# A transformer block on one core: the counted loops of four stages written out

**Profiler page.** One profiled execution on the slowest core, in us unless ns is written; L12 is line 12 of the kernel. 1 busy time (PEld: TensorE's weight loads), 2 busy tenths in 40 slices (PEclk: granted clock), 3 DMA queues, 4 the chain that ended last, 5 costly groups with the idle time before them and its releaser, 6 DMA issues. The chain is left out here.

```text
span 3189.5 us, 57742 instructions
## 1 busy us (share of the span) xinstructions
PE 2930.0 (92%) x20896; PEld 2052.0 (64%) x20896; DVE 2261.5 (71%) x3172; ACT 1445.4 (45%) x2420; POOL 765.8 (24%) x833
## 2 busy tenths in 40 slices
PE   8969999999999998599699999999999995999998
PEld 4633333333333333255488888888888885999998
DVE  7977776777767774288678887788887883555554
ACT  4534766767667677000122233232332322565564
POOL 4530212121212122244222222222222220010111
PEclk9977999999999999565799999999999998999999
DMA  6783545454536360466534433344333344555663
GB/s 211 267 220 64 90 78 91 77 91 79 90 68 100 69 101 21 148 193 183 178 75 121 94 92 89 87 98 111 93 88 86 87 120 155 210 201 203 211 212 107
DMA packets 364918, 395.53 MB, mean 124 GB/s; under 512 B 19537, under 2 KB 316882, under 8 KB 354258
## 3 DMA queue, kind: packets, MB, share of 16 engines
q1 hardware_dynamic: 364754, 393.15, 48.5%
HBM read 224.01 MB, written 168.30 MB: 123 GB/s over the span
## 5 line engine op out<-in xcount | busy, mean ns | idle before, releaser
L637 DVE TENSOR_REDUCE att_mx<-att_row_ps 128x1 f32<-128x1024 f32 (+7 forms) x768 | 710.6, 955 | 280.3 <-PE att_row_ps L703 268.2
L599 ACT ACTIVATE att_probs<-att_col_ps 128x512 f32<-128x512 f32 (+3 forms) x1536 | 675.2, 492 | 352.1 <-PE att_col_ps L725 339.9
L1231 PE MATMUL disp_ring<-moe_phi,moe_xfT 128*128 (+1 forms) x4096 | 487.5, 278 | 31.8 <-ACT disp_kept L1194 27.0
L1231 PEld LDWEIGHTS disp_ring<-moe_phi,moe_xfT 128*128 128x128 f32 x4096 | 480.7, 194 | 51.2 <-ACT disp_kept L1194 35.0
L700 PE MATMUL att_row_ps<-att_k,att_q 96*128 96x512 bf16 (+3 forms) x1536 | 459.9, 343 | 54.1 <-DMA att_k<-parts 25.1
L725 PE MATMUL att_col_ps<-att_q,att_k 99*128 99x512 bf16 (+3 forms) x1536 | 455.9, 336 | 40.7 <-ACT att_probs L599 20.5
L1218 POOL TENSOR_TENSOR disp_probs<-disp_probs,disp_inverse 128x1024 f32<-128x1024 f32 x128 | 301.1, 2352 | 797.4 <-DVE disp_inverse L1147 797.4
L1245 PE MATMUL disp_slots_ps<-disp_xf,disp_probs 128*128 128x256 f32 x2048 | 466.6, 381 | 5.9 <-POOL disp_probs L1218 5.9
L1199 ACT ACTIVATE disp_probs<-disp_probs 128x1024 f32<-128x1024 f32 x128 | 135.3, 1057 | 741.9 <-DVE disp_probs L1131 741.9
L1245 PEld LDWEIGHTS disp_slots_ps<-disp_xf,disp_probs 128*128 128x128 f32 x2048 | 381.8, 191 | 54.1 <-POOL disp_probs L1218 6.9
L725 PEld LDWEIGHTS att_col_ps<-att_q,att_k 99*128 99x128 bf16 x1536 | 142.6, 98 | 359.3 <-issue 250.0
(11 more groups left out here) (114 smaller groups left out, 3856.1 us busy)
## 6 DMA issues: line engine op xcount, KB each, us to landing
logits<-disp_kept SPq DMA_DIRECT2D x128, 512.0 KB, 5.1
comb_rows<-logits SPq DMA_DIRECT2D x64, 1024.0 KB, 5.2
parts<-qkv_parts SPq DMA_DIRECT2D x64, 384.0 KB, 2.8
att_q<-parts SPq DMA_DIRECT2D x192, 128.0 KB, 5.0
att_k<-parts SPq DMA_DIRECT2D x192, 128.0 KB, 7.6
v_ones<-qkv_v_ones SPq DMA_DIRECT2D x16, 1024.0 KB, 5.5
att_v<-v_ones SPq DMA_DIRECT2D x32, 512.0 KB, 10.3
att_T<-att_o_sb SPq DMA_DIRECT2D x32, 512.0 KB, 3.2
```

Of the source, the lines that this page charges most:

```text
L599: ins = act.activation(probs[i][:, h, 0:width], col_ps[slot][:, 0:width], ACT.Exp, scale=float(HD) ** -0.5)
L637: ins = dve.tensor_reduce(dst, src, AX.X, ALU.max)
L1231: ins = pe.matmul(ring[slot][:, b, :], xfT[:, e, b * S + t * P:b * S + (t + 1) * P], phi_sb[:, e, bass.ds(c * P, P)], start=(e == 0), stop ...
```

**Starting point.**

| | before |
|---|---|
| time, median of 3 runs | 3194.29 us (3191.57 to 3195.72) |
| profiled execution: its own time | 3191.3 us |
| profiled execution: span | 3189.5 us |
| TensorE (PE) busy | 2930.0 us, 92% |
| VectorE (DVE) busy | 2261.5 us, 71% |
| ScalarE (ACT) busy | 1445.4 us, 45% |
| GpSimd (POOL) busy | 765.8 us, 24% |
| instructions in the profile | 57742 |

**Task.**

```python
# x: (8, 1024, 256); 16 heads of 16; 64 experts with 32 slots each
h = layernorm(x)
q, k, v = split(h @ W_packed + b_packed)                   # projection
a = softmax(causal(q k^T / 4)) v                           # attention
x = x + layernorm(a @ W_out + b_out)                       # closing stage
f = layernorm(x)
logits   = einsum('bmd,dnp->bmnp', f, phi)                 # dispatch
dispatch = softmax(logits, axis=0)                         # over the batch
slots = einsum('bmd,bmnp->bnpd', f, dispatch)
y = einsum('bnpd,nde->bnpe', slots, W) + b                 # experts
combine = softmax(logits over (n, p))                      # combine
x = x + layernorm(einsum('bnpd,bmnp->bmd', y, combine))
```

**Patch.** The loops of projection, closing stage, dispatch and combine become Python loops, so that every pass is written out with constants. GpSimd's loop in combine and ScalarE's in the closing stage are written directly in their streams and stay loops, as does attention's.

```diff
-    for j in range(per):
-        body(j, j, 0)
-    with eng.Fori(1, total // per - 1) as i:
-        for j in range(per):
-            body(per * i + j, j, i)
+    for u in range(total - per):
+        body(u, u % per, u // per)
     for j in range(per + extra):
         body(total - per + j, j, total // per - 1)
...
         def chunk_loop(eng, body, last):
-            body(0, False)
-            with eng.Fori(1, CHUNKS) as c:
-                body(c, True)
+            for c in range(CHUNKS):
+                body(c, c > 0)
             last()
...
-                body(0, False)
-                with pool.Fori(1, CHUNKS) as c:
-                    body(c, True)
+                for c in range(CHUNKS):
+                    body(c, c > 0)
...
         def batches(eng, body):
-            for j in range(2):
-                body(j, j)
-            with eng.Fori(1, B // 2 - 1) as i:
-                for j in range(2):
-                    body(2 * i + j, j)
-            for j in range(2):
-                body(B - 2 + j, j)
+            for b in range(B):
+                body(b, b % 2)
```

**After the run.** Change in run time: -0.27%.

| | before | with the change |
|---|---|---|
| time, median of 10 runs | 3193.89 us (3190.45 to 3198.59) | 3184.98 us (3182.18 to 3190.30) |
| profiled execution: its own time | 3191.3 us | 3187.28 us |
| profiled execution: span | 3189.5 us | 3185.6 us |
| TensorE busy | 2930.0 us | 2926.2 us |
| instructions in the profile | 57742 | 54948 |

The time is 0.9973 of before, with a 95% interval of 0.9963 to 0.9983: about 8.9 us faster. The two profiled executions lie only 4 us apart, since single executions scatter by some 4 us either way; what moved must be read from single rows.

What follows compares the result with a forecast made beforehand. It took TensorE to set the pace in the touched stages; dispatch giving back an estimated 2 us, projection and combine about nothing, made 3192 us, with a range of 3182 to 3205 us.

Steps and rivals of the forecast that it cites:

- a loop's cost must show as idle time: Looped stages: register sums for wait counts and addresses, and the jump back, must show as idle time on the engine.
- next to none is left: TensorE's idle time to give back: none in projection's 60.00 us, at most 23.8 us in 920 us of dispatch.
- one interval of 3.75 us: Combine, turn to turn: 3.74 us written out, 3.75 us looped, so constants save about 0.01 us apiece.
- about nothing: Combine: constants save about 0.01 us per turn; the prediction said projection and combine give back about nothing.
- 2 us from dispatch: Dispatch: 0.1 to 0.2 us given back in each of 15 passes, an estimate of 2 us.
- the chain behind TensorE's short waits: Dispatch: chain from logits through DVE to ACT's copy, said mainly to explain TensorE's idle time, at most 23.8 us.
- the shift of the clock that was feared for the range: Closing stage, granted clock 0.56: small shifts could move the clock and so the stage by some us either way.
- the way to a slower kernel: Dispatch: fetching longer code stalls an engine about 1 us per 14 added chunks, some 3207 us; slower by over 0.2%: chance 0.20.

**Why the prediction was right in the range and wrong in the cause.**

**The main cause.** The kernel became 8.9 us faster (3193.89 to 3184.98 us) because combine's loop no longer jumps back. Before the change, at the one jump between its two passes, TensorE stood idle for 4.41 us and then ran about 3 us at a granted clock of 0.51, 5.93 us lost in the trace. The other 3 us of the 8.9 stand in no row that was read; the 95% interval of the gain runs from 5.4 to 11.8 us, so chance can account for them. With combine alone written out the kernel took 3185.48 us where the kernel before, in 26 runs, took 3192.52, 7.0 us less; with everything but combine written out it took 3191.74 us, no measurable gain. With two jumps in combine instead of one it took 3200.14 us, with two idle stretches of 4.64 and 4.23 us.

**What the jump waits for.** A pass of combine's loop had 2048 recorded matmuls and weight loads on TensorE, a pass of dispatch 1056, and dispatch jumped back 14 times with no such stretch. When a pass of dispatch was made two chunks long, 2112 of them, each of its six jumps showed one, and the kernel took 3207.71 us, 15 us more. So a jump back costs where the pass is long.

The wait goes with code that has to be brought again. From 1770 to 2570 us, in the middle of dispatch, the queue that brings TensorE's instructions moved no packet in the kernel before, whose loop repeated a pass of one chunk; it moved 62 packets with passes of two chunks, whose code had all run once by then, and 50 with every chunk written out. That this queue, q8 in the page, is TensorE's is inferred from its pace: in 120 us of combine it brought 8 packets while TensorE ran 16 tiles, about one pass of 2048. In combine's one gap a packet of code came in the 4.41 us in which TensorE stood idle, as one did in each of attention's six waits and in both gaps of the kernel with two jumps in combine. The profile names no releaser for the wait, so that it ended with this fetch is the reading that fits these rows, and no row by itself.

The Trainium skill, page "Runtime: NRT & Kernel Launch", section "Instruction fetch mechanics", states that a taken branch whose target is not in the current window of two pages waits for a fetch of the target, and gives TensorE room for 2048 instructions. The traces agree that a long jump back fetches and waits. On the size the two figures of that section differ, as it puts 256 instructions into a block of 16 KiB, and the measurement decides: a pass of 1056, a little over four such blocks, jumped back 14 times without a wait, so the window of TensorE is here more than two blocks. The room of 2048 fits the passes of 2048 and 2112, which waited, but not attention: its pass has 1800 recorded matmuls and weight loads (7200 matmuls over 8 batches, with a weight load each) and 140 recorded instructions of other kinds, and it waits at each of its six jumps. The limit thus lies between a pass of 1056 and one of attention's length, and no run here says where.

**The prediction's steps.** It said that a loop's cost must show as idle time and that next to none is left. The first half holds for 4.41 us of the 5.93 lost at the jump; the rest was a slower clock, under which TensorE counts as busy. The second half is the step that failed. It was read from stretches of projection and dispatch and from one interval of 3.75 us inside a pass of combine, which says what registers cost but not what the jump costs. The jump lies between two passes, in an interval of 9.68 us that was not looked at, while the waits of the kernel before already held the row: 4.4 us for issue, once, on combine's products.

It expected "about nothing" from combine; with combine alone written out the kernel was 7.0 us faster. It expected 2 us from dispatch, through constants on the chain behind TensorE's short waits. That chain did not shorten: per looped chunk TensorE's period was 67.52 us before and 67.57 after, and its wait for ScalarE's copy was 1.17 us before and 1.24 after. With everything but combine written out there was no measurable gain, so projection, closing stage and dispatch together gave nothing that shows. In the closing stage the last turn began at 1547.08 us before and 1547.46 after; the shift of the clock that was feared for the range did not come.

It named as the way to a slower kernel that the longer code stalls an engine for 1 us in each added chunk. The instruction queues brought 1.3 MB more (2.06 to 3.00 and 0.31 to 0.69 MB), and no such stall is in the trace, where a chunk took 67.57 us written out and 67.52 in the loop: code in sequence kept up, as forecast. Fetching matters here only at jumps, which the prediction did not think of.

The forecast of 3192 us was thus in effect a forecast of no change. A gain of over 0.2%, which is what came (0.27%), had been given a chance of 0.25 only. That 3184.98 us fell in the range of 3182 to 3205 us, near its lower end, was luck: the width was argued from the closing stage's clock, which had no part in it.

**What to carry to other kernels.**

Where an engine that sets the pace runs a loop, look at the interval across the jump back, not inside a pass, and count the waits put down to issue: as many as there are jumps means that the loop pays for each. Packets on the instruction queue, in a stretch where a loop only repeats itself, say the same: in dispatch there were none where the jumps cost nothing, and 62 where they cost. A short pass may pay nothing, as dispatch's 14 jumps did. So writing a loop out is worth about the number of jumps times what the interval across one is longer, here 5.93 us, of which the row of waits shows 4.41; shortening a pass that pays is the other way, not tried here. Attention's loop still pays 20.1 us of idle time for its six jumps in the kernel after, more than this change gained; writing it out was not tried either.

**What was not expected of the hardware.**

The price of a jump varied: 4.2 to 4.6 us of idle time in combine, up to 3.8 in attention, and, with passes of two chunks in dispatch, two short pieces of 0.94 and 0.51 us at one jump, with 20 matmuls between them. The data transfers were heaviest where the gaps were longest: a DMA share of 1.07 (378 GB/s) beside combine's gap, and 0.00 to 0.09 in five of six stretches looked at around the gaps of dispatch; the sixth, around the piece of 0.51 us, had 1.17. That the transfers delay the fetch would fit; no run tested it, so it stays open.

After the wait of 4.41 us in combine the granted clock was 0.51 for about 3 us, where it had been 1.00 before it. Register operands cost dispatch nothing: written out with constants, a chunk was longer by 0.05 us.
